# V of the second block moved into attention slots 13 to 15, V of block 0 by column halves, output weights issued earlier

**Profiler page.** One profiled execution on the slowest core, in us unless ns is written; L12 is line 12 of the kernel. 1 busy time (PEld: TensorE's weight loads), 2 busy tenths in 40 slices (PEclk: granted clock), 3 DMA queues, 4 the chain that ended last, 5 costly groups with the idle time before them and its releaser, 6 DMA issues.

```text
span 1081.3 us, 21868 instructions; the slowest of 8 cores (1075.3 to 1081.3 us)
## 1 busy us (share of the span) xinstructions
PE 969.1 (90%) x5686; PEld 484.6 (45%) x5686; DVE 748.4 (69%) x1329; ACT 779.8 (72%) x2068; POOL 155.2 (14%) x325
## 2 busy tenths in 40 slices
PE   0786999999999999999998679899999999999962
PEld 0333555555555555555554434343434343434320
DVE  1311566677776777767797776858878786969796
ACT  0232777788777877878778765758787878787676
POOL 0100000000000000000001101040415050507061
PEclk9997899999999999999999879999999999999987
DMA  8999879569695674966646822030606060513415
GB/s 228 222 201 156 155 156 191 145 144 198 182 210 128 134 180 129 206 136 157 156 131 168 166 78 69 1 98 2 195 2 196 1 196 23 174 43 115 156 59 194
DMA packets 212388, 148.21 MB, mean 137 GB/s; under 512 B 132247, under 2 KB 189847, under 8 KB 210590
## 3 DMA queue, kind: packets, MB, share of 16 engines
q1 hardware_dynamic: 209902, 132.24, 47.0%
q0 software_dynamic: 2368, 14.58, 8.5%
HBM read 94.23 MB, written 50.37 MB: 134 GB/s over the span
## 4 chain that ended last, share of the span: by engine, by line
PE 70%; DVE 10%; issue 9%; ACT 4%; DMA 3%; SPq 2%; DVEq 1%; ACTq 0%; POOLq 0%; POOL 0%
PE D L396 40%; PE D L381 7%; PE T L314 3%; PE AV L329 3%; PE S L301 2%; PE S L421 2%; PE S L444 2%; DVE tmp L1015 2%; PE X L462 2%; DVE Y L1029 2%; DMA F<-wv 2%; PE AV L421 1%; PE X L340 1%; PE T L421 1%; PE T L444 1%
## 5 line engine op out<-in xcount | busy, mean ns | idle before, releaser
L617 ACT ACTIVATE Pe<-S,nm 128x128 bf16<-128x128 f32 x512 | 180.9, 366 | 26.1 <-DVE nm L938 21.6
L396 PE MATMUL D<-wv,xT 128*128 128x512 bf16 x512 | 126.9, 396 | 42.6 <-DVE wv L1096 31.0
L938 DVE TENSOR_REDUCE nm<-S 128x4 f32<-128x512 f32 x128 | 88.1, 689 | 86.0 <-PE S L301 85.3
L396 PE MATMUL D<-wfc,attT 128*128 128x512 bf16 x512 | 124.2, 387 | 0.9 <-DVE s L972 0.9
L396 PE MATMUL D<-xT,wq 128*128 128x512 bf16 x512 | 121.2, 382 | 0.0
L396 PE MATMUL D<-xT,wk 128*128 128x512 bf16 x512 | 119.8, 379 | 0.0
L948 DVE TENSOR_TENSOR Pn<-Pe,rl 128x512 bf16<-128x512 bf16 x128 | 88.7, 693 | 23.3 <-DVE rl L944 23.0
L617 ACT ACTIVATION_READ_ACCUMULATOR Pe<-S,nm 128x1 f32 x512 | 104.3, 204 | 0.0
L396 PEld LDWEIGHTS D<-wv,xT 128*128 128x128 bf16 x512 | 56.0, 116 | 91.3 <-issue 53.3
L653 ACT ACTIVATE PT<-T 128x512 bf16<-128x512 bf16 x128 | 76.4, 597 | 25.8 <-PE T L314 25.2
L421 PE MATMUL S<-h,w 128*128 128x512 bf16 x256 | 77.8, 386 | 6.5 <-ACT h L689 6.5
(11 more groups left out here) (189 smaller groups left out, 1922.1 us busy)
## 6 DMA issues: line engine op xcount, KB each, us to landing
xr<-xr SPq DMA_DIRECT2D x32, 512.0 KB, 5.9
s_scr<-s SPq DMA_DIRECT2D x32, 512.0 KB, 4.8
sL<-s_scr SPq DMA_DIRECT2D x24, 512.0 KB, 6.7
out<-oT SPq DMA_DIRECT2D x24, 384.0 KB, 2.8
QX<-Qs SPq DMA_DIRECT2D x32, 256.0 KB, 4.2
V<-v_scr SPq DMA_DIRECT2D x128, 64.0 KB
x_scr<-x1T SPq DMA_DIRECT2D x32, 256.0 KB, 4.1
xT<-x_scr SPq DMA_DIRECT2D x32, 256.0 KB, 4.7
```

The lines of the kernel that those rows point to most:

```text
L396: mm = te.matmul(out, l, r, start=(k == 0), stop=(k == 7))
L617: ins = a.activation(Pe[u % 2][:, g * 128:(g + 1) * 128], S[u % 2][:, g * 128:(g + 1) * 128], AF.Exp, bias=nm[:, j:j + 1], scale=1.0, accu ...
L938: v.tensor_reduce(nm[:, j:j + 4], S[u % 2][:, :].rearrange("p (g t) -> p g t", g=4), AX.X, ALU.max, negate=True).then_inc(sNM, 1)
```

**Timings so far.**

| | before |
|---|---|
| median of 3 runs | 1085.73 us (1085.07 to 1089.88) |
| profiled execution | 1083.18 us |
| its span, slowest core | 1081.3 us (cores 1075.3 to 1081.3) |
| TensorE busy | 969.1 us (90%) |
| ScalarE busy | 779.8 us (72%) |
| VectorE busy | 748.4 us (69%) |
| GpSimd busy | 155.2 us (14%) |
| TensorE's share of the chain that ended last | 70% |
| granted clock of the cores | 0.968 to 0.971 |

**Computes.**

```python
def _L0_attn_ref(x, Wq, Wk, Wv, Wfc):
    b, s, dm = x.shape
    h, hd = (16, 64)
    Q = (x @ Wq.T).reshape(b, s, h, hd)
    K = (x @ Wk.T).reshape(b, s, h, hd)
    V = (x @ Wv.T).reshape(b, s, h, hd)
    scores = jnp.einsum('bshd,bstd->bsht', Q, K) / math.sqrt(hd)
    attn = jax.nn.softmax(scores, axis=-1)
    out = jnp.einsum('bsht,bstd->bshd', attn, V).reshape(b, s, dm)
    return out @ Wfc.T

x = _layernorm(x + _L0_attn_ref(x, Wq, Wk, Wv, Wfc))
x = _layernorm(x + _L0_ffn_ref(x, ...))     # three cycles of a 1024-1024-512-256-1 network
```

**Modification.** V of block 1 (8 chunks) stands in slots 13, 14 and 15 with 2, 3 and 3 chunks, instead of slots 10 to 13 with 2 each; slots 0 to 11 hold two chunks each of block 0, and slot 12 none. The V chunks of block 0 are computed in the order 0, 2, 4, 6, 1, 3, 5, 7, so the first column half of all tokens comes first. SyncE stores block 1's V two slots later. GpSimd issues the load of the output weights when block 1's x has landed and the first half of Q and K has been moved, instead of when V of block 0 has been gathered.

```diff
-R0 = [3] * 4 + [2] * 10 + [0] * 2
+R0 = [2] * 12 + [0, 2, 3, 3]
@@ plan()
             for ch in range(sum(R0[:p]), sum(R0[:p + 1])):
-                add_dense("VQKV"[ch // 8], ch // 24, ch % 8, t)
+                add_dense("VQKV"[ch // 8], ch // 24, (0, 2, 4, 6, 1, 3, 5, 7)[ch] if ch < 8 else ch % 8, t)
@@ gpsimd_program
         load_x(1)
-        g.wait_ge(dVl[0], 256)
+        g.wait_ge(dXT[1], 16)
+        g.wait_ge(dQK[0], 96)
         g.dma_start(wfc[:, :], dwfc.ap()).then_inc(dWF, 16)
@@ sync_program
-            if 11 <= t <= 14:
-                store_v(t - 7)
+            if 13 <= t <= 16:
+                store_v(t - 9)
```

**Forecast.** From about 112 us TensorE never waits, so early attention costs reach the end in full; before that loads set the pace. Chunks 5 us net, less 1 for K, plus 2.5 for pk: about +6.5, 1092 us, range 1085 to 1099.

**Effect.** The kernel now needs 1.7% more time.

| | before | after |
|---|---|---|
| ratio of after to before | | 1.0167, 95% interval 1.0128 to 1.0206 |
| undisturbed runs | 1084.25 to 1089.88 us | 1103.44 and 1106.12 us |
| profiled execution | 1083.18 us | 1106.12 us |
| span, slowest core (all cores) | 1081.3 us (1075.3 to 1081.3) | 1104.3 us (1089.0 to 1104.3) |
| mean of the eight spans | 1078.4 us | 1097.2 us |

Two of the four runs after were disturbed (1200.8 and 1202.2 us, one die at a granted clock of 0.86 to 0.89) and pull the plain median to 1153.44 us; the ratio, and the times and ratios of the experiments, leave such runs out. The kernel is 1.67% slower, about 18 us.

A forecast was written before the change was run, and what follows sets the result against it.

The forecast's parts named there:

- pk may land 0 to 6 us later, by my estimate 2.5: SyncE's queue before the scores: output weights sent at about 88 us beside gathers and pk delay pk by about 2.5 us.
- Five more chunks behind the softmax, 5 us net: TensorE, first attention slots: five more V chunks at 1.75 us behind the first softmax, 8.8 us, cost 5 us net.
- the two terms set against the 8.8 us of work: TensorE: about 2 us go into gaps of slots 14 and 15, about 2 return by leaving the half-speed clock sooner.
- K ends about 1 us sooner: Last K chunks: block 0's V by column halves starts TensorE three chunks sooner; K ends at best at 75.95, about 1 us gained.
- No wait for the output weights shows before, so nothing is gained: Output weights' load: going out at about 88 us instead of 100.00 gains nothing, as no wait for them showed before.
- The way to the other side: pk some 8 us sooner, through K ending sooner and unhindered shuffles, would give about 1082 us; chance of faster 0.10.

**Why the prediction was wrong.**

I predicted 1092 us, in 1085 to 1099, with a chance of 0.60 for slower. The ratio puts the kernel at about 1103.5 us (1.0167 x 1085.4), and it was measured at 1103.44 and 1106.12. The direction was right, the size was not.

**The main cause of the slowdown is the earlier load of the output weights.** It starts at about 90 us instead of 99, runs for 16 to 17.5 us beside the 16 gathers of block 0's V, and all but stops them. On the kernel before, this one moved wait alone took the time to 1.0134 of before (1.0090 to 1.0178), some 14.5 us. On the changed kernel, putting it back alone brought the time from 1.0167 down to 1.0043 of before (1.0019 to 1.0067).

- **The step that failed: "pk may land 0 to 6 us later, by my estimate 2.5".** `pk` is the 12 KB load behind the gathers on SyncE's queue, and VectorE starts on the scores only with it. It landed 14.8 us later as the mean of eight cores (98.5 to 113.3 us), and 22 us later on core 7; some 1.5 us of the 14.8 are not the overlap's, as the last weight conversion too started that much later in the profiled execution (72.4 instead of 70.9 us). I had treated the output weights as one more user of a shared path, and no row stood behind the 2.5. For 10 us on core 7 the DMA engines' time went 95.6% to the queue of the output weights, which moved 1.64 MB in 100 packets of 16 KB, and 6.4% to SyncE's queue with the gathers, 0.13 MB in 266 packets of 0.5 KB. Before, on core 0, SyncE's queue moved 0.58 MB in 3.7 us without the output weights beside it, twelve times as fast. SyncE's queue stood for 10.21 us on its eleventh gather, and 19.3 to 21.2 us instead of 7.9 to 9.9 passed before pk, which stands behind the gathers, could be issued. The rows for a better estimate were all in the trace of before: the output weights took 16.7 us from issue to landing, and the packets of SyncE's queue were of half a kilobyte.

  The Trainium skill, in DMA: Bandwidth & Descriptors, section Queues, rings and completion order, says that each DMA engine "round-robins between the queue rows it has work for, at *packet* granularity". The trace is nearer to turns by packet than to shares by byte: 266 packets against 100, at a thirtieth of the size, though 2.7 to 1 is not strict turn-taking. That this is the whole mechanism is argued, not shown: no run here had the output weights in smaller packets, and none kept the other seven cores, which load the same 4 MB at about the same time, from doing so.

- **Five more chunks behind the softmax, 5 us net: right in its size.** With the output weights put back to their old place the rest of the change cost 0.43% (0.19 to 0.67), 4.7 us, and the stretch from pk to the end of slot 16's second Q chunk grew from 16.5 to 21.8 us. Before, seven of block 1's eight V chunks filled time in which TensorE waited for pk in any case. Of the two terms set against the 8.8 us of work, the gaps gave 1.6 us instead of 2: TensorE's idle time in that stretch fell from 4.9 to 3.3 us, means of eight cores. That the half-speed clock gave back the other 2 is not shown. In the changed kernel TensorE did leave it sooner, 6 to 9 us after pk instead of 12 to 17, but of the first 24 us after pk it spent some 8 us there both before and after the change, means of eight cores; before, all eight cores were at full speed when pk came and fell from it 1 to 9 us later. The row behind this term came from one core, so that the term fits is in part luck.

- **K ends about 1 us sooner: nothing came of it.** With V of block 0 by column halves alone the kernel took 0.9987 of before (0.9965 to 1.0009). I read the slowest core, where the last two K chunks had 1 us to gain behind the last weight conversion; on four of eight cores they had none. And a TensorE that runs ahead waits for the next quarters: on core 7 of the changed kernel it waited 2.70 us ahead of the last pair, which then ran in 5.30 us at half the clock instead of 3.61.

- **No wait for the output weights shows before, so nothing is gained: right**, and it should have carried more weight. At its old place the load landed at 117.2 us on core 0, and the first matmul that reads it ran at 125.8, so moving it could win nothing; it could only meet something that had no slack.

- **The way to the other side**, pk 8 us sooner because K ends sooner and the shuffles go out unhindered, did not come: pk came 14.8 us later.

pk itself is only where the wait shows. In the changed kernel with pk loaded ahead of the gathers VectorE started at 91 to 96 us, and the first weighted sum then waited for V until 110 to 122 us; the kernel took 1099.56 us, 1.0124 of before, which the changed kernel's interval does not exclude.

A second load takes part: block 2's x, which GpSimd issues the moment the output weights have landed. Held back until V was there, it let pk land within 3.3 to 4.6 us of its issue on all cores instead of up to 10.9. pk then came at 110.5 us, mean of eight cores, against 113.3 in the changed kernel and 98.5 before, so at pk some 12 of the 14.8 us are there without it and at most 3 go with it. In the timed runs its share does not show: they stayed at 1.0158 of before (1.0129 to 1.0188) against 1.0167 (1.0128 to 1.0206). What stays open is why cores 1, 3, 5 and 7 were hit by it more than the others.

**What to carry to other kernels.**

A load with no wait behind it should not be started earlier without asking what else is in flight then: one large transfer can hold a row of small ones that lie on the path for nearly its whole duration. Look up two things before pricing an overlap of transfers, the packet sizes of both queues and the landing time of the larger one, and take that landing time as the first estimate of the delay rather than a share of the bandwidth: here the mean delay was 14.8 us beside a load of 16 to 17.5, and more on the cores where the next large load followed. Work that fills a wait is free only while it stands in the wait; moved behind it, it costs time: here five chunks, 8.8 us of work, cost about 5.

**What the runs showed of the hardware.**

- A queue of 0.5 KB packets got 0.13 MB through in 10 us beside a queue of 16 KB packets that got 1.64 MB; without that queue it got 0.58 MB in 3.7 us. The large transfer took hardly longer than at its old place, where it ran beside other loads: 16.8 us from issue to landing against 16.3, means of eight cores.
- An issue on SyncE's queue does not always return at once: on core 7 ten gathers of 64 KB went out in 0.45 to 1.04 us each, and the eleventh took 10.21 us, until 3.6 us before the large transfer had landed. All that stands behind it on that queue is late too, a 12 KB load included.
- After the wait of 24.19 us for the first softmax (core 7) TensorE was at its lower clock, 1.2 GHz by a granted 0.50 from 101 to nearly 128 us, and a V chunk took 3.62 us where another took 1.89 at 2.4 GHz, a granted 1.00.
